# Adding x to the output planes by accumulating DMAs, and one step for gate and last column factors

**Profiler page.** How to read it: one execution, slowest core, us unless ns; L and a number is a source line. 1 busy time by engine, 2 the same in 40 slices (tenths; PEclk the granted TensorE clock), 3 DMA queues, 4 the chain that set the end, 5 groups by cost and what they waited for, 6 DMA issues and landing times.

```text
span 290.1 us, 3736 instructions; the slowest of 8 cores (286.0 to 290.1 us)
## 1 busy us (share of the span) xinstructions
PE 278.3 (96%) x1280; PEld 215.9 (74%) x1280; DVE 159.4 (55%) x733; ACT 107.1 (37%) x192; POOL 42.1 (15%) x48
## 2 busy tenths in 40 slices
PE   7579999999999999999999999999999999999995
PEld 7457888888887888888888778887898955445472
DVE  0348637453341027324009301686899999998855
ACT  1355627181250064232047413173537603314210
POOL 4134614312111211211120000000000000004000
PEclk9998999999999999999999999999999999999999
DMA  2898994422332242233222000000994991001507
GB/s 72 233 315 259 320 331 171 146 73 72 108 111 72 72 133 89 72 111 106 75 72 72 0 2 0 0 2 1 296 339 92 215 203 21 0 1 72 219 23 266
DMA packets 9570, 35.10 MB, mean 121 GB/s; under 512 B 1616, under 2 KB 1744, under 8 KB 8400
## 3 DMA queue, kind: packets, MB, share of 16 engines
q1 hardware_dynamic: 4944, 18.09, 21.0%
q0 software_dynamic: 4608, 16.78, 17.5%
HBM read 26.47 MB, written 4.19 MB: 106 GB/s over the span
## 4 chain that ended last, share of the span: by engine, by line
PE 90%; DMA 6%; ACT 2%; DVE 1%; issue 0%; DVEq 0%
PE acc L912 57%; PE turn_ps L1002 5%; PE turn_ps L1022 4%; PE acc L1107 3%; PE turn_ps L1033 2%; PE turn_ps L1035 2%; DMA w_raw<-wt,row_of 2%; DMA x_raw<-xt 2%; PE acc L1033 2%; PE acc L1035 2%; PE acc L1081 2%; PE acc L1067 2%; PE acc L942 1%; DMA ids_sb<-ids 1%; PE acc L1086 1%; PE logit_ps L948 1%
## 5 line engine op out<-in xcount | busy, mean ns | idle before, releaser
L912 PE MATMUL acc<-x_hi,w_hi 128*128 128x512 f32 x176 | 68.6, 390 | 0.0
L912 PE MATMUL acc<-x_hi,w_lo 128*128 128x512 f32 x176 | 68.5, 389 | 0.0
L912 PE MATMUL acc<-x_lo,w_hi 128*128 128x512 f32 x176 | 68.5, 389 | 0.0
L628 DVE TENSOR_TENSOR w_lo<-w_raw,w_hi 128x1024 fp32r<-128x1024 f32 x32 | 38.7, 1222 | 53.8 <-ACT w_hi L360 50.8
L316 POOL DMA_INDIRECT w_raw<-wt,row_of x32 | 38.0, 1188 | 112.4 <-PE acc L912 91.9
L912 PEld LDWEIGHTS acc<-x_hi,w_hi 128*128 128x128 f32 x176 | 33.0, 188 | 7.5
L912 PEld LDWEIGHTS acc<-x_hi,w_lo 128*128 128x128 f32 x176 | 33.0, 188 | 7.0
L912 PEld LDWEIGHTS acc<-x_lo,w_hi 128*128 128x128 f32 x176 | 33.0, 188 | 7.0
L360 ACT ACTIVATE w_hi<-w_raw 128x1024 fp32r<-128x1024 f32 x31 | 32.1, 1050 | 9.0 <-DMA w_raw<-wt,row_of 9.0
L912 PE MATMUL acc<-w_hi,x_hi 128*128 128x512 f32 x64 | 25.6, 400 | 0.0
L912 PE MATMUL acc<-w_hi,x_lo 128*128 128x512 f32 x64 | 25.0, 391 | 0.0
(11 more groups left out here) (164 smaller groups left out, 356.9 us busy)
## 6 DMA issues: line engine op xcount, KB each, us to landing
x_raw<-xt SPq DMA_DIRECT2D x8, 512.0 KB, 7.4
planes<-xr SPq DMA_DIRECT2D x4, 1024.0 KB, 10.3
grouped<-cond_rows SPq DMA_DIRECT2D x12, 256.0 KB, 5.9
out<-planes SPq DMA_DIRECT2D x4, 512.0 KB, 2.8
out<-planes SPq DMA_DIRECT2D x8, 256.0 KB, 2.0
wb_raw<-wb SPq DMA_DIRECT2D x1, 1024.0 KB, 11.0
grouped<-cond_last SPq DMA_DIRECT2D x4, 256.0 KB, 15.3
w_raw<-wt,row_of POOLq DMA_INDIRECT x32, 4.2
```

What stands on the lines that cost most here:

```text
L628: tt(w_lo[:, slot, :, :], w_raw[:, slot, :].rearrange("p (k c) -> p k c", k=UNIT_CHUNKS), w_hi[:, slot, :, :].bitcast(F32), ALU.subtract). ...
L912: mm = nc.tensor.matmul(acc[part][:], halves[a][:, cut], whole[b], start=(chunk == 0 and m == 0), stop=(chunk == CHUNKS - 1 and m == 2))
```

**Starting point.**

- time, median of 3 runs: 293.07 us (291.69 to 311.05)
- time of the profiled execution: 292.12 us
- its span on the slowest core (core 4): 290.1 us
- spans of the 8 cores: 286.0 to 290.1 us
- PE busy in the span: 278.3 us (96%)
- DVE busy in the span: 159.4 us (55%)
- ACT, POOL busy in the span: 107.1 us (37%), 42.1 us (15%)
- 245 to 261 us: PE, DVE busy: 15.31 of 16 us, 15.55 of 16 us
- 261 to 278 us: PE, DVE busy: 16.63 of 17 us, 14.10 of 17 us
- 278 to 290 us: PE, DVE busy: 8.95 of 12 us, 6.15 of 12 us

**Reference program.**

```python
w = weight[adapter_ids]                          # one 2048x2048 matrix for each sequence
z = jnp.einsum('bsi,boi->bso', x, w)             # the large product
z_norm = z * jax.lax.rsqrt(jnp.mean(z * z, -1, keepdims=True) + RMS_EPS)
H_res = sinkhorn_log((z_norm @ W_res.T).reshape(B, T, 4, 4) + H_res_base)   # 50 iterations
H_pre = softmax(z_norm @ W_pre.T + H_pre_base)
H_post = softmax(z_norm @ W_post.T + H_post_base)
g = sigmoid(gate)[0]
H_res = (1.0 - g) * I + g * H_res                # 4x4 for each token
streams = z.reshape(B, T, 4, 512)
y = einsum('btnc,btn->btc', streams, H_pre) @ W_branch
x_mixed = einsum('btij,btjc->btic', H_res, streams)
out = x + x_mixed + einsum('btc,btn->btnc', y, H_post)
```

**Patch.** x no longer goes into the planes ahead of the sums, and TensorE no longer adds it by an identity. Instead GpSimd's queue issues eight DMAs (two planes each, 512 KB) that add x in SBUF to what the planes hold: for the second half after ScalarE's copy of the branch part, for the first half after ScalarE's copy of the finished sum and ahead of the store. The two kept planes are gone: all eight planes of the second half are added by VectorE. The chain's last plain iteration and the two steps that applied gate and diagonal become an iteration whose last step applies column factors and gate together; the diagonal is now a product of a constant matrix with the same masks, into the same PSUM sums. Keep-warm transposes now also fill 16 steps of the first chain's end, and 20 instead of 8 of the second's.

```diff
-KEPT = 2
-ADDED = GROUP_PLANES + KEPT
+PAIRS = PLANES // 2
...
-WARM_BLOCKS, WARM_STEPS, WARM_END = 18, 8, 12
+WARM_BLOCKS, FIRST_WARM_STEPS, WARM_STEPS, WARM_END = 18, 20, 20, 12
...
-MATRIX = ["gated rows", "add diagonal"]
+END = ["row sum", "row reciprocal", "scale rows", "column sum", "column reciprocal",
+       "gated columns"]
 STEPS = (START + COLUMNS + PLAIN * (FIRST_ITERATIONS - 2) + ABSORB
-         + PLAIN * (SECOND_ITERATIONS - 1) + MATRIX)
+         + PLAIN * (SECOND_ITERATIONS - 2) + END)
...
@@ SyncE
-            sp.wait_ge(acc_done, STREAMS * TILES)
-            for t in range(TILES):
-                sp.dma_start(planes[:, t * QUARTERS:(t + 1) * QUARTERS, :],
-                             xr[t, :, :].rearrange("p (q c) -> p q c", c=C)
-                             ).then_inc(planes_in[t], 16)
...
             for n in range(0, GROUP_PLANES, 2):
-                sp.wait_ge(first_out, n + 2)
+                sp.wait_ge(x_added[n // 2], 16)
                 sp.dma_start(out[n // 2, :, :].rearrange("p (e c) -> p e c", c=C),
                              planes[:, n:n + 2, :]).then_inc(stored, 16)
             for n in range(GROUP_PLANES, PLANES):
-                if n < ADDED:
-                    sp.wait_ge(kept_out, n - GROUP_PLANES + 1)
-                else:
-                    sp.wait_ge(added_out, n + 1 - ADDED)
+                sp.wait_ge(added_out, n + 1 - GROUP_PLANES)
                 sp.dma_start(out[n // 2, :, n % 2 * C:(n % 2 + 1) * C], planes[:, n, :]
...
@@ GpSimd
+            nc.gpsimd.memset(gate_diag[:], 0.0).then_inc(diag_zero, 1)
...
+            def add_x(pair, done, count):
+
+                pool.wait_ge(done, count)
+                t, q = divmod(2 * pair, QUARTERS)
+                nc.gpsimd.dma_start(
+                    planes[:, 2 * pair:2 * pair + 2, :],
+                    xr[t, :, q * C:(q + 2) * C].rearrange("p (q c) -> p q c", c=C),
+                    accum_op=ALU.add).then_inc(x_added[pair], 16)
+
+            for pair in range(GROUP_PLANES // 2, PAIRS):
+                add_x(pair, base_ready, 2 * pair + 2 - GROUP_PLANES)
...
+            for pair in range(GROUP_PLANES // 2):
+                add_x(pair, first_out, 2 * pair + 2)
...
@@ ScalarE
-            for n in range(ADDED, PLANES):
+            for n in range(GROUP_PLANES, PLANES):
                 copy_base(n)
             copy_spread()
             for n in range(GROUP_PLANES):
                 copy_first_out(n)
-            for n in range(GROUP_PLANES, ADDED):
-                copy_kept_out(n)
...
@@ VectorE
+                scalars(gate_diag[:, :, 0:NRES:STREAMS + 1],
+                        ones[:].unsqueeze(2).to_broadcast([P, GROUP_TILES, STREAMS]),
+                        gate[:, 2:3], None, ALU.mult).then_inc(diag_ready, 1)
...
-                elif what == "gated rows":
-                    rows = "p (r j) -> p r j"
+                elif what == "gated columns":
+                    rows = "p (r i) -> p r i"
                     ins = nc.vector.scalar_tensor_tensor(
-                        out=kernel_g.rearrange(rows, j=STREAMS),
-                        in0=work_g.rearrange(rows, j=STREAMS), scalar=gate[:, 1:2],
-                        in1=flat(A).unsqueeze(2).to_broadcast(
+                        out=kernel_g.rearrange(rows, i=STREAMS),
+                        in0=work_g.rearrange(rows, i=STREAMS), scalar=gate[:, 1:2],
+                        in1=flat(B).unsqueeze(2).to_broadcast(
                             [P, GROUP_TILES * STREAMS, STREAMS]), op0=ALU.mult, op1=ALU.mult)
-                elif what == "add diagonal":
-                    diagonal = kernel_g.rearrange("p (t f) -> p t f", f=NRES)[
-                        :, :, 0:NRES:STREAMS + 1]
-                    ins = scalars(diagonal, diagonal, gate[:, 2:3], None, ALU.add)
...
             def add_base(n):
                 dve.wait_ge(mixed, n + 1)
-                dve.wait_ge(base_ready, n - ADDED + 1)
+                dve.wait_ge(x_added[n // 2], 16)
...
-            for n in range(ADDED, PLANES):
+            for n in range(GROUP_PLANES, PLANES):
                 add_base(n)
...
@@ TensorE, sum_base
-                pe.wait_ge(planes_in[t], 16)
-                nc.tensor.matmul(bank[:], y_block[:, t, n % QUARTERS, :], y_sb[:, t, :],
-                                 start=True, stop=False)
-                return nc.tensor.matmul(bank[:], ident[:], planes[:, n, :], start=False,
-                                        stop=whole)
+                return nc.tensor.matmul(bank[:], y_block[:, t, n % QUARTERS, :], y_sb[:, t, :],
+                                        start=True, stop=whole)
...
+            def spread_part(g, q, matrix, first, last):
+                width = GROUP_TILES * NRES
+                place = (g * QUARTERS + q) * width
+                return nc.tensor.matmul(logit_ps[:, place:place + width],
+                                        select[:, q, :, :].rearrange("p j k -> p (j k)"),
+                                        matrix, start=first, stop=last, skip_group_check=True)
+
+            def spread_diagonal(g):
+
                 if g > 0:
                     pe.wait_ge(spread_copied, 1)
+                pe.wait_ge(masks_ready, 3)
+                pe.wait_ge(diag_ready, 1)
+                for q in range(QUARTERS):
+                    spread_part(g, q, gate_diag[:].rearrange("p t f -> p (t f)"), q == 0, False)
+
+            def spread_matrix(g):
                 pe.wait_ge(chain_step[g], CHAIN)
-                pe.wait_ge(masks_ready, 3)
-                width = GROUP_TILES * NRES
                 for q in range(QUARTERS):
-                    place = (g * QUARTERS + q) * width
-                    mm = nc.tensor.matmul(logit_ps[:, place:place + width],
-                                          select[:, q, :, :].rearrange("p j k -> p (j k)"),
-                                          kern[g][:], start=True, stop=True)
+                    matrix = kern[g][:].rearrange("p (t j i) -> p t i j", j=STREAMS, i=STREAMS)
+                    mm = spread_part(g, q, matrix, False, True)
                 mm.then_inc(kern_spread, 1)
...
@@ TensorE, mix_second
-                if n >= ADDED and before < GROUP_PLANES:
-                    pe.wait_ge(first_out, before + 1)
-                elif n >= ADDED:
-                    pe.wait_ge(kept_out, before - GROUP_PLANES + 1)
+                if before >= GROUP_PLANES:
+                    pe.wait_ge(added_out, before - GROUP_PLANES + 1)
                 pe.wait_ge(late_block_ready, pair + 1)
                 nc.tensor.matmul(bank[:], late_block[:, t, q, :], rows_of(n),
-                                 start=(n >= ADDED), stop=True).then_inc(mixed, 1)
+                                 start=True, stop=True).then_inc(mixed, 1)
...
@@ TensorE, order
-            for n in range(ADDED, PLANES):
+            for n in range(GROUP_PLANES, PLANES):
                 base_of(n)
-            pe.wait_ge(base_ready, PLANES - ADDED)
+            pe.wait_ge(base_ready, PLANES - GROUP_PLANES)
             begin(len(mix_bank) - 2)
             begin(len(mix_bank) - 1)
+            for left in range(FIRST_WARM_STEPS, 4, -1):
+                pe.wait_ge(chain_step[0], CHAIN - left)
+                keep_warm(2, logit_ps)
+            spread_diagonal(0)
             spread_matrix(0)
...
-            for n in range(GROUP_PLANES, ADDED):
-                begin(n)
-
+
+            spread_diagonal(1)
             pe.wait_ge(first_out, GROUP_PLANES)
             for left in range(WARM_STEPS, 0, -1):
                 pe.wait_ge(chain_step[1], CHAIN - left)
```

More of the change, by code:

```diff
@@ L162, in build @@
         gate = sb("gate", [P, 3])
+        gate_diag = sb("gate_diag", [P, GROUP_TILES, NRES])
         square_sum = sb("square_sum", [P, TOKENS])
@@ L192, in build @@
         base_in, wall_in, wb_in = sem("base_in"), sem("wall_in"), sem("wb_in")
-        planes_in = [sem(f"planes_in{t}") for t in range(TILES)]
+        x_added = [sem(f"x_added{p}") for p in range(PAIRS)]
         cond_grouped = sem("cond_grouped")
@@ L198, in build @@
         gate_exp, gate_ready = sem("gate_exp"), sem("gate_ready")
+        diag_zero, diag_ready = sem("diag_zero"), sem("diag_ready")
         first_hi_ready = sem("first_hi_ready")
@@ L225, in build @@
         mixed = sem("mixed")
-        first_out, kept_out, added_out = sem("first_out"), sem("kept_out"), sem("added_out")
+        first_out, added_out = sem("first_out"), sem("added_out")
         stored = sem("stored")
@@ L511, in copy_base @@
             def copy_base(n):
-                act.wait_ge(base_summed, n - ADDED + 1)
-                nc.scalar.activation(planes[:, n, :], turn_ps[(n - ADDED) % 2][:], ACT.Copy
+                m = n - GROUP_PLANES
+                act.wait_ge(base_summed, m + 1)
+                nc.scalar.activation(planes[:, n, :], turn_ps[m % 2][:], ACT.Copy
                                      ).then_inc(base_ready, 1)
@@ L526, in copy_first_out @@
```

(20 more changed lines are left out.)

**Estimate beforehand.** The prediction took VectorE's second chain of small dependent steps, not TensorE, to bind the kernel's end; 293.1 us less 0.5 us for the shorter chain end gave 292.6 us, range 289.5 to 297.0.

**Effect.** Change in run time: +1.2%.

The changed kernel is slower: the ratio of its time to that of the kernel before is 1.0125 (95% interval 1.0085 to 1.0164), about 3.6 us of 292. The profiled execution took 295.25 us with a span of 293.4 us on core 0; the page before was that of core 4 with 290.1 us. From its end to the end of the span it is 88.9 us before and 92.4 us after (medians of the eight cores): 3.6 us more, as in the ratio.

What follows compares the result with a forecast made beforehand.

Steps and rivals of the forecast that it cites:

- The transfers of x: Early half's 512 KB transfers between copy and store: start near 265 us, 5 us each, done before the second half stores.
- The way to the other side that was named: Slow accumulating transfers land near 290 us, hold up the in-order store queue; end slips 8 us to about 301; slower 0.13.
- TensorE "will now be early, wait for that chain and do the first half some 2 us sooner": At the first chain's spread: 13.8 us of additions leave TensorE, first half some 2 us sooner, then longer wait for second chain.
- The diagonal's 0.8 us: Eight diagonal products for each half on TensorE, about 0.8 us like the spread, were to fall into its waits.
- The end of the chain: Second chain's gate and diagonal steps go, the last column step takes the gate: about 0.5 us less on the path.
- The late half's transfers have time enough: The second half's 512 KB transfers of x were to have about 25 us to land.

**Why the prediction was wrong.**

The change made the kernel slower by a ratio of 1.0125 (1.0085 to 1.0164), about 3.6 us, where half a microsecond less was forecast. The main cause is that an accumulating transfer keeps the DMA engines busy about 1.7 times as long as the same transfer without accumulation, and that those of the first half start so late that they are still running when the second half wants to store. The first half's 2.1 MB of x took 11.3 to 12.3 us of all 16 engines on the eight cores, against 6.4 to 7.2 us as plain writes. On the slowest core they were in flight from 267 to 284 us and the stores were pushed behind them: the time from the start of VectorE's last addition to the end grew from 3.1-3.6 us to 6.0-7.7 us. With the same transfers plain instead of accumulating (which leaves that addition out) the ratio falls to 1.0034 and that tail to 3.1-4.4 us. With the accumulating transfers 3.5 to 4.4 us earlier, by leaving out the 32 keep-warm transposes that the change had put ahead of them, the ratio falls to 1.0010 and the tail to 3.6-5.2 us; a quarter of that gain is not the transfers' but the second spread's (TensorE's step behind the second chain), which no longer comes late.

- **The transfers of x, "at 5 us each (half of that row) it is done before the second half stores": this is the step that failed.** The price came from plain loads of 1,024 KB that landed in 10.3 us, halved for 512 KB. The first half's four accumulating ones landed in 6.6 to 10.9 us on the slowest core, the last of them 16.9 us after the first was issued. They follow each other within 6 us and share the engines, with each other and with the stores, so time on the engines was to be added up, not landing times taken side by side: at 188 GB/s, as full engines moved them, 2.1 MB are 11.2 us, where stores alone moved 372 GB/s. The Trainium skill, DMA: Bandwidth & Descriptors, Rules for kernel authors, says that an accumulating DMA reads its destination and writes it later. The lower rate agrees with that; the second read itself no run shows.
- **The way to the other side that was named had the right cause and the wrong path.** Accumulating transfers several times slower than plain ones were to hold up the in-order store queue until about 290 us, with the end at 301 us. They took the engines 1.7 times as long and landed by 284.3 us. And the order of the queue cost nothing: with the second half's stores on another queue, issued as early as 280 us, the ratio was 1.0127. It is the engines that are shared, so the stores are late in any order.
- **TensorE "will now be early, wait for that chain and do the first half some 2 us sooner": wrong.** Counted from the end of the large product, the first spread (TensorE's step behind the first chain) came at 59.6 to 60.7 us on the eight cores, before at 58.8 to 59.5 us, so about 1 us later. 13.8 us of additions did leave TensorE, but part of them had filled a wait: without them TensorE stood 3.2 to 3.9 us ahead of the last branch product, until ScalarE, in the order of its program behind the second chain's logarithms, had rounded its input. The 12 products behind this wait ran at a granted clock of 0.50 to 0.68, so in large part at 1.2 instead of 2.4 GHz, and took 4.2 to 5.5 us instead of 3.2 to 3.3 us before. Then came the branch products of two more planes (1.7 us), which had been made later when these planes were kept in PSUM, and 3.5 us of added transposes, which had no term in the sum at all. The diagonal's 0.8 us, which was to fall into a wait, stood on the path behind them. Without these transposes the first spread came at 56.2 to 57.6 us, sooner than before, as forecast. The lateness, in turn, set when the accumulating transfers could start.
- **The end of the chain: the forecast 0.5 us was there and was mostly given back.** From its first step to its end the second chain took 74.6 us before and 73.8 to 74.2 us after. But TensorE came late to its 38 keep-warm transposes, ahead of the second spread in the program (4.4 us, before 14 of them in 1.9 us, another growth without a term), and the spread followed the chain by 0.2 to 1.5 us instead of 0.1 to 0.4 us. With the transposes ahead of the first spread left out it followed by 0.06 us on six of eight cores.
- **The late half's transfers have time enough: right.** They were issued from 249.7 to 255.1 us on the slowest core, landed in 9.8 us at most, and the additions behind them never waited for them.

What stays open: with the first half's x added by TensorE again and the 32 transposes left out, the ratio was 1.0034 (1.0004 to 1.0063), though seven of the eight traced cores show the whole gain of the shorter chain. On the eighth TensorE's clock fell and its spread came 1.4 us late. Over all executions the cores at a mean granted clock above 0.99 were 0.6 us quicker than before, those at 0.988 or below not, and one of the latter was the slowest in eight of ten. That the clock fell there in the same place is likely but not shown, and 0.3 us outside the cores' spans are unexplained.

**What to carry to other kernels.**

An addition moved from a compute engine to an accumulating DMA is not free: price it by engine time (here about 1.7 times that of the plain transfer), add up all that is in flight, and ask whether it starts before or inside the stretch in which the stores need the same engines. Starting it 3.5 to 4.4 us earlier won back 2.3 of the 3.5 us that the tail had grown (medians of the cores); giving the late part back to TensorE brought the old tail back, but no kernel faster than before. Work that leaves an engine may uncover the next wait of its program instead of making it early. Keep-warm work in front of a dependent step is harmless only while the engine is early; once it is late, it stands on the path in full, and needs a term of its own in the sum.

**What the runs showed of the hardware.**

- Accumulating from HBM into SBUF ran at 181 to 188 GB/s with the 16 engines full, in two kernels; plain transfers on the same queue took 308 GB/s of engine time, and stores alone 372 GB/s. For the same 2.1 MB that was 11.3 to 12.3 us of all 16 engines accumulating and 6.4 to 7.2 us plain.
- An accumulating transfer of 512 KB kept GpSimd for 0.87 us at the issue (median), the plain one for 0.53 to 0.59 us.
- TensorE at full clock waited 3.2 to 3.9 us on the eight cores, and its next 12 products ran at a granted clock of 0.50 to 0.68 and took 4.2 to 5.5 us, where the same 12 without a wait took 3.2 to 3.3 us. Without the 32 transposes it waited 0.7 to 2.25 us ahead of the second chain's 38 transposes: they took 4.58 us on 13 of 16 cores (two kernels) and 6.00 us, at a granted clock of 0.72, on three; waits of 1.35 and 2.25 us are in both groups.
